# An eight-core graph kernel: the first two operations of one inverse root move from GpSimd to ScalarE, and one scan moves ahead of two results

### What does this kernel compute?

```python
def _layernorm(x, axis=-1, eps=1e-05):
    m = jnp.mean(x, axis=axis, keepdims=True)
    v = jnp.var(x, axis=axis, keepdims=True)
    return (x - m) / jnp.sqrt(v + eps)
...
        masks = (relation[None] == rel_ids[:, None, None, None]).astype(x.dtype)   # 4 relations, per graph
        h = jnp.einsum('rbnm,bmd->rbnd', masks, x)
        y = jnp.einsum('rbnd,rdo->bno', h, weight)
        return y + bias
...
        def step(h, _):                      # the layer norm in here has weight ln_w and bias ln_b
            h = h + 0.01 * jnp.tanh(h)
            h = h * jax.nn.sigmoid(h)
            h = _layernorm(h, ln_w, ln_b)
            h = jnp.einsum('bsc,dc->bsd', h, W) + b
            return (h, None)
        x, _ = jax.lax.scan(step, x, None, length=N_ITERS)      # 30 steps
...
    x = x + _L0_gnn_ref(_layernorm(x, axis=-1), L0_gnn_adj, adj, L0_gnn_weight, L0_gnn_bias)
    x = x + _L0_ffn_ref(_layernorm(x, axis=-1), L0_ffn_ln_w, L0_ffn_ln_b, L0_ffn_W, L0_ffn_b)
```

### What was edited?

The shift and the first guess of group 2 (duo 3) go from GpSimd to ScalarE: the shift ahead of the copy of duo 3's transpose, the guess behind it, both as activations with a bias column that GpSimd fills once. VectorE's third scan goes ahead of results 3 and 4. ScalarE makes the tanh of graph 6 ahead of duo 0's SiLU; that of graph 1 keeps its place but is written at the end of the step before. TensorE adds the tanhs in the order 0, 1, 2, 3, 6 and, behind duo 0's transposes, 7 (before: 1, 0, 3, 2, and 6, 7 behind them), and makes product 6 ahead of 7.

```diff
--- before.py
+++ after.py
@@ -70,6 +70,7 @@
 BLOCK = 3 * DEGREE + 4
 SCAN = WAVE * BLOCK
 ROOT_OPS = 3
+ROOT_BY_POOL = (0, 1)
 ROOT_GROUPS = ((0, 1), (1, 3), (3, 4))
 GROUP_OF = tuple(r for j in range(DUOS) for r, (first, end) in enumerate(ROOT_GROUPS) if first <= j < end)
 
@@ -161,6 +162,8 @@
         st = sb("st", [P, DUOS, 6])
         factors = sb("factors", [P, WAVES, SCAN])
         coefs = sb("coefs", [P, len(ROOT_FACTORS), SCAN])
+        eps_column = sb("eps_column", [P, 1])
+        magic_column = sb("magic_column", [P, 1])
         root = sb("root", [P, WAVES, SCAN])
         mean_r = sb("mean_r", [P, WAVES, WAVE])
 
@@ -322,6 +325,8 @@
             nc.gpsimd.memset(ident[:], 0.0).then_inc(zeroed, 1)
             nc.gpsimd.memset(factors[:], 0.0).then_inc(zeroed, 1)
             nc.gpsimd.memset(coefs[:], 0.0).then_inc(zeroed, 1)
+            nc.gpsimd.memset(eps_column[:], P * EPS).then_inc(zeroed, 1)
+            nc.gpsimd.memset(magic_column[:], MAGIC).then_inc(zeroed, 1)
             pool.wait_ge(zeroed, 3)
             nc.gpsimd.affine_select(out=ident[:], in_=ident[:], compare_op=ALU.not_equal, fill=1.0, base=0,
                                     pattern=[[-1, P]], channel_multiplier=1).then_inc(ident_ready, 1)
@@ -380,7 +385,7 @@
             for j in range(PER_WAVE, DUOS):
                 pool.wait_ge(duo_root[j], ROOT_OPS)
             for i in range(STEPS):
-                for r in range(len(ROOT_GROUPS)):
+                for r in ROOT_BY_POOL:
                     root_start(i, r)
                 for g in BY_ACT:
                     add_bias(i, g)
@@ -471,6 +476,25 @@
                 act.wait_ge(turned[j], i + 1)
                 nc.scalar.copy(g_t[:, j], gt_of_duo[j]).then_inc(gt_ready[j], 1)
 
+            def root_shift(i, r):
+
+                if i > 0:
+                    act.wait_ge(group_op[r], ROOT_OPS * i)
+                else:
+                    act.wait_ge(zeroed, 5)
+                    for j in range(*ROOT_GROUPS[r]):
+                        act.wait_ge(duo_root[j], ROOT_OPS)
+                for j in range(*ROOT_GROUPS[r]):
+                    act.wait_ge(stats_ready[j], FIRST_STEP + i + 1)
+                nc.scalar.activation(group_shifted(r), group_variances(r), ACT.Identity, bias=eps_column[:, 0:1]).then_inc(
+                    group_op[r], 1)
+
+            def root_guess(i, r):
+
+                act.wait_ge(group_op[r], ROOT_OPS * i + 1)
+                nc.scalar.activation(group_guess_bits(r), group_shifted_bits(r), ACT.Identity, bias=magic_column[:, 0:1],
+                                     scale=-0.5).then_inc(group_op[r], 1)
+
             def scaled_result(i, g):
 
                 j, e = divmod(g, DUO)
@@ -478,21 +502,26 @@
                 act.wait_ge(group_op[GROUP_OF[j]], ROOT_OPS * (i + 1))
                 nc.scalar.activation(V[:, j, e], result_ps[g], ACT.Copy, scale=root_of(g)).then_inc(scaled[g], 1)
 
+            tanh_of_graph(0, 1)
             for i in range(STEPS):
-                tanh_of_graph(i, 1)
                 tanh_of_graph(i, 0)
                 tanh(i, 1)
                 tanh(i, 2)
+                tanh_of_graph(i, 6)
                 silu(i, 0)
-                tanh_of_graph(i, 6)
                 tanh_of_graph(i, 7)
                 silu(i, 1)
                 silu(i, 2)
                 copy_gt(i, 0)
                 silu(i, 3)
-                for j in range(1, DUOS):
-                    copy_gt(i, j)
+                copy_gt(i, 1)
+                copy_gt(i, 2)
+                root_shift(i, 2)
+                copy_gt(i, 3)
+                root_guess(i, 2)
                 scaled_result(i, 5)
+                if i + 1 < STEPS:
+                    tanh_of_graph(i + 1, 1)
 
 
         @block.vector
@@ -718,10 +747,10 @@
                 g_stats(i, 3)
                 result(i, 0)
                 root_scan(i, 1)
-                for g in (1, 2, 3, 4):
-                    result(i, g)
+                result(i, 1)
+                result(i, 2)
                 root_scan(i, 2)
-                for g in (6, 7):
+                for g in (3, 4, 6, 7):
                     result(i, g)
 
 
@@ -798,7 +827,7 @@
                 j, e = divmod(g, DUO)
                 pe.wait_ge(h_ready[g], 1)
                 nc.tensor.matmul(u_ps[g], ident[:], H[:, j, e], start=True, stop=False)
-                if g == 1:
+                if g == 0:
                     warm_up(WARM_BEFORE_STEPS)
                 pe.wait_ge(tanh_ready[g if j in (0, 3) else j * DUO], 1)
                 nc.tensor.matmul(u_ps[g], ident[:], T[:, j, e], start=False, stop=True).then_inc(sum_ready[g], 1)
@@ -823,22 +852,23 @@
                 nc.tensor.matmul(result_ps[g], g_t[:, j, e], w_eff[:], start=False, stop=True,
                                  skip_group_check=True).then_inc(product_ready[g], 1)
 
-            for g in (1, 0, 3, 2, 6, 7):
+            for g in (0, 1, 2, 3, 6):
                 first_h_plus_tanh(g)
             for i in range(STEPS):
                 if i > 0:
-                    for g in (1, 0, 3, 2):
+                    for g in (0, 1, 2, 3, 6):
                         plus_tanh(i, g)
                 turn(i, 0)
                 if i > 0:
-                    plus_tanh(i, 6)
                     plus_tanh(i, 7)
-                for j in (1, 2):
-                    turn(i, j)
+                else:
+                    first_h_plus_tanh(7)
+                turn(i, 1)
+                turn(i, 2)
                 product(i, 0)
                 product(i, 1)
                 turn(i, 3)
-                for g in (2, 5, 3, 4, 7, 6):
+                for g in (2, 5, 3, 4, 6, 7):
                     product(i, g)
 
 
```

### What does the profiler show before the change?

One profiled execution on the slowest core, in us unless ns is written; L12 is line 12 of the kernel. 1 busy time (PEld: TensorE's weight loads), 2 busy tenths in 40 slices (PEclk: granted clock), 3 DMA queues, 4 the chain that ended last, 5 costly groups with the idle time before them and its releaser, 6 DMA issues. The chain is left out here.

```text
span 159.4 us, 4258 instructions; the slowest of 8 cores (158.2 to 159.4 us)
## 1 busy us (share of the span) xinstructions
PE 153.3 (96%) x1232; PEld 142.5 (89%) x1232; DVE 145.4 (91%) x523; ACT 134.3 (84%) x472; POOL 61.2 (38%) x250
## 2 busy tenths in 40 slices
PE   7969899999999999999999999999999999999991
PEld 7848899999999999999999999999999999999891
DVE  1868996999999999999999999999999999999993
ACT  4475517999989999999989999999999999999990
POOL 4005403455534443343333444433433333444341
PEclk9999999999999999999999999999999999999998
DMA  5630000000000000000000000000000000000003
GB/s 135 167 109 4 2 0 0 6 2 0 0 6 0 0 2 4 0 0 2 4 0 4 0 4 2 0 0 6 0 0 2 4 0 0 2 6 0 2 0 132
DMA packets 1607, 2.43 MB, mean 15 GB/s; under 512 B 176, under 2 KB 816, under 8 KB 1584
## 3 DMA queue, kind: packets, MB, share of 16 engines
q1 hardware_dynamic: 1152, 1.64, 3.5%
q10 hardware_dynamic: 432, 0.52, 1.3%
HBM read 1.64 MB, written 0.52 MB: 14 GB/s over the span
## 5 line engine op out<-in xcount | busy, mean ns | idle before, releaser
L823 PE MATMUL ps<-w_eff,g_t 128*128 128x128 f32 x480 | 66.3, 281 | 0.0
L823 PEld LDWEIGHTS ps<-w_eff,g_t 128*128 128x128 f32 x480 | 58.2, 191 | 2.1 <-ACT g_t L472 0.3
L703 DVE SCALAR_TENSOR_TENSOR ps<-ps,root,b_row 128x128 f32<-128x128 f32 x174 | 53.0, 349 | 3.4 <-DVE root L688 0.5
L810 PE MATMUL ps<-T,ident 128*128 128x128 f32 x348 | 50.9, 282 | 0.0
L506 DVE BATCH_NORM_STATS2 st<-G 128x6 f32<-128x256 f32 x120 | 48.4, 425 | 1.6 <-ACT G L468 1.6
L472 ACT COPY g_t<-ps 128x256 f32<-128x256 f32 x120 | 43.5, 401 | 6.0 <-PE ps L816 6.0
L810 PEld LDWEIGHTS ps<-T,ident 128*128 128x128 f32 x348 | 45.6, 191 | 0.4 <-ACT T L459 0.2
L374 POOL TENSOR_SCALAR factors<-st 128x8 f32<-128x8 f32 (+1 forms) x90 | 19.8, 220 | 64.3 <-DVE st L506 62.1
L816 PE MATMUL ps<-ident,G 128*128 128x128 f32 x240 | 43.5, 284 | 0.0
L468 ACT ACTIVATE G<-ps 128x256 f32<-128x256 f32 x90 | 36.2, 402 | 1.7 <-PE ps L804 1.4
L816 PEld LDWEIGHTS ps<-ident,G 128*128 128x128 f32 x240 | 27.2, 142 | 5.6
(11 more groups left out here) (58 smaller groups left out, 82.1 us busy)
## 6 DMA issues: line engine op xcount, KB each, us to landing
out<-o_sb SPq DMA_DIRECT2D x2, 256.0 KB, 2.2
adj_in<-in_adj ACTq DMA_DIRECT2D x2, 128.0 KB, 2.9
x_in<-in_x SPq DMA_DIRECT2D x2, 128.0 KB, 2.7
x_in<-in_x SPq DMA_DIRECT2D x1, 256.0 KB, 8.4
adj_in<-in_adj ACTq DMA_DIRECT2D x1, 256.0 KB, 8.6
gw_sb<-in_L_gnn_weight SPq DMA_DIRECT2D x1, 256.0 KB, 8.6
rows<-in_vectors SPq DMA_DIRECT2D x1, 256.0 KB, 6.4
fw_sb<-in_L_ffn_W SPq DMA_DIRECT2D x1, 64.0 KB, 8.5
```

Source lines behind the costliest of these rows:

```text
L703: done = stt(out=into, in0=result_ps[g], scalar=root_of(g), in1=x1b[:, j, e] if final else b_row[:], op0=ALU.mult, op1=ALU.add)
L810: nc.tensor.matmul(u_ps[g], ident[:], T[:, j, e], start=False, stop=True, skip_group_check=True).then_inc(sum_ready[g], 1)
L823: nc.tensor.matmul(result_ps[g], g_t[:, j, e], w_eff[:], start=False, stop=True, skip_group_check=True).then_inc(product_ready[g], 1)
```

### What were the times without the change?

| | |
|---|---|
| time, median of 3 runs | 161.12 us (160.92 to 161.45) |
| profiled execution, its own time | 161.24 us |
| its span, first to last instruction | 159.4 us |
| TensorE busy | 153.3 us (96%) |
| VectorE (DVE) busy | 145.4 us (91%) |
| ScalarE (ACT) busy | 134.3 us (84%) |
| GpSimd (POOL) busy | 61.2 us (38%) |
| granted TensorE clock, all cores | 0.996 to 1.000 of full speed |

### What happened to the run time?

The kernel now needs 1.7% more time.

The changed kernel takes 163.93 us (median of 4 runs, 162.85 to 165.34) against 161.02 us (160.70 to 161.45). Run for run it is slower by the ratio 1.0169 (95% interval 1.0136 to 1.0202), which is 2.7 us. The ratios leave out executions in which some cores ran or started late, as core 5 did in the profiled one of 165.34 us, while the medians hold all executions.

The account below looks back on a forecast made before the run. The prediction took the steps as bound by a ring of waits through ScalarE, TensorE and VectorE. A net 0.03 us a step gave 29 x 0.03 = 0.9 us, and 161.1 + 0.9 = 162.0 us, range 159.0 to 164.5.

Parts of the forecast that it names:

- The result 3 step of the prediction: VectorE's third scan ahead of result 3 delays duo 1's tanh by 0.06 to 0.15 us; net 0.03 us a step.
- The root operations: On ScalarE around its fourth copy: the shift falls into a 0.19 us wait, the guess costs net 0 to 0.05 us.
- The rival, that VectorE itself binds: VectorE almost never idle, so the closed gap saves 0.05 us or more a step: about 159.6 us; faster overall 0.36.

### Why the prediction had the sign right and the cause wrong

**Main cause.** The new order of tanhs, additions and products costs the most, and the largest single part of it is one exchange. The change lets TensorE add the tanh of graph 0 before that of graph 1, while ScalarE still makes graph 1's first. TensorE then begins its additions 0.49 us instead of 0.32 us after ScalarE begins the pair, and both additions stand behind the second tanh, where before one of them began while the second tanh ran. Duo 0's SiLU needs both sums. In the kernel before, the exchange by itself cost 3.7% (1.0349 to 1.0394), 0.23 us in each step: TensorE's additions began 0.17 us later, and duo 0's SiLU then stood 0.81 us instead of 0.75 behind their start. In the changed kernel with only this exchange undone the ratio to the kernel before was 1.0068 (1.0039 to 1.0097) against 1.0169 (1.0136 to 1.0202) with it: about 1.0% of the time, 1.6 of the 2.7 us. The changed kernel pays less for it than the kernel before because graph 6's tanh fills most of the wait: with that tanh behind the SiLU again, its addition back behind duo 0's transposes, and graph 0 still first, the time rose to 167.53 us (ratio 1.0396).

**The whole of the order.** With the two root operations on ScalarE and the scan moved, but every tanh, addition and product in its old place, the kernel took 161.12 us, ratio 1.0037 (1.0003 to 1.0071). The order in all is therefore worth 1.3% of the 1.7%. The traces agree: from the first step's 64-column scan to the last step's it is 127.43 us before, 130.14 after the change and 127.81 with the old order, so that 2.3 of 2.7 us come with the order. The parts don't simply add up. With the exchange alone undone the same distance is 128.66 us, 1.5 less than after the change; with only the root operations given back to GpSimd it is 129.10, 1.0 less.

**The result 3 step of the prediction failed.** It said that the scan in front of result 3 would delay that result, so hold duo 1's tanh 0.06 to 0.15 us longer and lengthen the step by a net 0.03 us. The scan moved by itself gave the ratio 0.9998 (0.9959 to 1.0036) and a step of 4.38 against 4.37 us. The tanh was indeed 0.10 us later, but the next two intervals on ScalarE shrank from 0.33 and 0.33 us to 0.28 and 0.30: duo 2's tanh, the next in line, had stood just behind GpSimd's bias of graph 5, and the delay went into that wait. The prediction allowed for "part" to be regained; nearly all was.

**The root operations were priced about rightly for a step, without a term of their own in the sum.** The prediction put the guess at 0 to 0.05 us net, let the shift fall into a gap, and added up one net 0.03 us a step, which it drew from result 3. The two alone cost 0.03 us a step, ratio 1.0042 (1.0003 to 1.0081). Given back to GpSimd in the changed kernel they took 0.03 us off the step too (4.47 to 4.44 us), with a ratio of 1.0084 (1.0045 to 1.0122) left. By the times that is 0.85% rather than 0.42%, and the intervals are too wide to say whether the two differ. By the traces, from the first step's 64-column scan to the last's, it is 1.0 us in the changed kernel, 0.7 us in the kernel before and 0.4 us in that with the scan moved as well; why they cost most beside the new order isn't shown. ScalarE's fourth copy, which waits for its transposes in both kernels, started 0.07 us behind their end with the shift in front of it, instead of 0.03 us.

**The order was not priced at all.** The prediction's sum, 0.9 us, had no term for the tanhs, the additions or the products, and gave no reason for that. The measured 2.7 us lay inside the range but three times above the sum, and its one priced term turned out to be nearly nothing, so the direction and the range held by luck. The rows to see it by were in the trace of the kernel before. The additions' first weight load came at 85.63 us, 0.05 us behind the end of the first tanh (85.31 + 0.27 = 85.58) and 0.11 us behind the start of the products' last load, the distance at which loads follow each other anyway: neither ScalarE nor TensorE left any slack there. The second tanh ended only at 85.31 + 0.44 = 85.75, so that additions which begin with graph 0 had to start later by at least 0.12 us.

**The rival, that VectorE itself binds, failed.** It wanted about 159.6 us from the closed gap in front of result 6. With the scan alone moved, result 6 came 0.20 us earlier against ScalarE's first tanh (0.63 us behind it instead of 0.83), and the time didn't move (ratio 0.9998).

The Trainium skill, "TensorE: Matmul & The Clock Gate", section "Step-by-step: what each phase is for", says that only weight loads are pulled ahead on TensorE and that "the MATMULs themselves stay in program order". The trace agrees on the matmuls: with the exchange alone, graph 1's tanh had ended some 0.17 us before graph 0's, and still its addition stood behind graph 0's, which began 0.05 us after the end of graph 0's tanh (87.82 against 87.77). The Trainium skill, "Perfetto Trace Analysis", in its opening note, calls matmul busy time a bad metric for judging how close a kernel is to the roofline. It hides this wait too: with the exchange alone, the row of matmuls reads as busy across it (the products' twelve last from 86.27 for 1.65 us, to 87.92, and the additions start at 87.82), while by the weight loads the additions come 1.56 us after the start of the products' twelve (86.26 to 87.82) instead of 1.39 us (84.24 to 85.63).

What stays open is the rest of the order: the ratio is 1.0068 (1.0039 to 1.0097) with the first two additions back in place and 1.0037 (1.0003 to 1.0071) with the whole order back. These intervals overlap, but by the traces 0.85 us lies between the two (128.66 against 127.81 us from the first step's 64-column scan to the last's), a third of the loss. Graph 2 ahead of 3, product 6 ahead of 7 and graph 6's tanh ahead of duo 0's SiLU were not taken apart further.

### What carries over to other kernels?

When a diff reorders several engines, write for each consumer the order in which its producer makes its inputs, and look for a pair that the two sides now take in opposite order; an engine that executes in order can pay for it in every step (0.23 of 4.37 us here), and the exchange costs nothing to undo. A delay of a producer counts only as far as the consumers behind it aren't already waiting for something else, so follow it for three or four instructions before it enters the sum. Price every hunk of the diff, also those that move no work.

### What did the runs show of the hardware that was not expected?

- ScalarE's waits show only in part as idle time, because the busy time of one activation (0.41 us) reaches beyond the 0.31 to 0.33 us after which the next can start. In the run with graph 0 first and graph 6's tanh put back, the SiLU started 0.56 us after the start of duo 2's tanh, 0.25 us later than where it needn't wait. Only 0.15 us of that lies behind the end of the tanh (88.50 + 0.41 = 88.91, SiLU at 89.06), and the view of waits named a cause for it in hardly any step. The distance from start to start shows all of it.
- An activation on 128x8 or 128x20 elements has a busy time of 0.30 to 0.31 us, more than the 0.27 us of a tanh on 128x128, and the next instruction started 0.21 to 0.22 us after it.
- From the first addition's weight load to duo 0's SiLU it was 0.81 us in all four kernels that add graph 0 first and in which the SiLU waited for the sums, and 0.75 us in the kernel before, where graph 1 is first. ScalarE waits for graph 1's sum in an instruction of its own and for graph 0's with the SiLU itself. With graph 0 first, the separate wait ended last, and the SiLU started 0.10 us after the end of the last addition (88.53 to 88.63, with the exchange alone); with graph 1 first it started 0.04 us after it (86.35 to 86.38, kernel before). No run separates this 0.06 us from the rest of the exchange, and the ends of matmuls are modelled.
